# First loads reordered, the rotary table in eight DMAs, six stack DMAs issued by ScalarE, in a two-block transformer step on eight cores

## What was changed

The first loads are issued in another order: modulation weights and batch 0's tokens first. The 384 KB load of `w` becomes three of 128 KB (q, k, and v with output), each with a semaphore of its own, and `regroup`, which copies the q and k weights, runs once for q and once for k. The 512 KB rotary table, one DMA before, becomes four DMAs for q and four for k, with separate semaphores. Of batch 0's 15 stack DMAs, six (two of the four groups of query rows in each of three parts) are issued by ScalarE (`stack_too`) instead of SyncE. The other nine, and all of batches 1 to 3, stay on SyncE. The late loads for the experts, issued ahead of batch 0's stack before, now come behind it. The places of nearly all stages of the kernel are new numbers, so the order on each engine changes throughout. The number of matmuls on zeros in block 0's table falls from 70 to 64. The arithmetic is unchanged.

The diff, with most of the lists of places left out:

```diff
@@ -225,8 +225,8 @@
     oT = sb("oT", [P, 2, S])
     y = sb("y0", [P, 2, S])
 
-    in_c, in_first, in_mod, in_vec, in_ident, in_w, in_rope, in_mask = (
-        sem("in_" + n) for n in "c first mod vec ident w rope mask".split())
+    in_c, in_first, in_mod, in_vec, in_ident, in_wq, in_wk, in_w, in_rope, in_rope_k, in_mask = (
+        sem("in_" + n) for n in "c first mod vec ident wq wk w rope rope_k mask".split())
     in_x = [sem(f"in_x{b}") for b in range(B)]
     columns_set, first_ready, firstps, half_tanh, silu_half, gated, modps, dve_mod, setps, ready_d, power_set, s_zero, s_ones = (
         sem(n) for n in "columns_set first_ready firstps half_tanh silu_half gated modps dve_mod setps ready power_set zero ones".split())
@@ -234,7 +234,7 @@
      s_rs, s_nrm, s_oT, s_oTc, s_wo, s_y, s_yT, s_add, s_raw, s_agg, s_bo, s_keep) = (
         sem(n) for n in ("mom rstd xhat xT hT qk rope sum hi lo v vc S max ST exp pv pvc bt nT nTc rs nrm oT oTc wo y yT "
                          "add raw agg bo keep").split())
-    s_stack, s_wqk, still_set = sem("stack"), sem("wqk"), sem("still_set")
+    s_stack, s_wqk, still_set, s_stack_too = sem("stack"), sem("wqk"), sem("still_set"), sem("stack_too")
     s_row = [sem(f"row{q}") for q in range(NQ)]
 
     projbank, pvbank = g.bank[0], g.bank[3]
@@ -242,27 +242,46 @@
     stbank = g.bank[6:8]
     END = B - 1
 
-    def stacked(b):
-
-        return (b + 1) * SPLIT * (1 + QUAD) * 16
+    OF = ((2, 1), (0, 1), (2, 3))
+    SHARE = 2
+
+    def query_rows(eng, p, part, of_q, n, moved):
+        at = part * GROUP + n * DH0
+        eng.dma_start(apart[at:at + DH0, p, :, n, :].bitcast(F32),
+                      halves[n * GROUP:(n + 1) * GROUP, of_q, :].bitcast(F32)).then_inc(moved, 16)
+
+    def stacked(eng, b):
+
+        eng.wait_ge(s_stack, ((b + 1) * SPLIT * (1 + QUAD) - SPLIT * SHARE) * 16)
+        if b == 0:
+            eng.wait_ge(s_stack_too, SPLIT * SHARE * 16)
 
     def sync(sp):
         tokens = I["x"].rearrange("b (j p) d -> b p j d", p=P)
         loads = [(cT[:, :, :], I["cT"].rearrange("l p b -> p l b"), in_c),
                  (wmod[:, 0, 0:FIRST, :].rearrange("p j e -> p (j e)"), I["wmod"][0, :, 0:FIRST * D], in_first),
                  (g.x[:, 0:T, :], tokens[0], in_x[0]), (g.ident[:, :], I["ident"], in_ident),
-                 (w[:, :, :].rearrange("p m e -> p (m e)"), I["w0"], in_w), (g.vec[:, :], I["vec"], in_vec),
-                 (rope[:, :, :].rearrange("p m s -> p (m s)"), I["rope0"].rearrange("(r n) m s -> n r (m s)", n=QUAD), in_rope),
+                 (w[:, 4:6, :].rearrange("p m e -> p (m e)"), I["w0"][:, 4 * D:6 * D], in_w), (g.vec[:, :], I["vec"], in_vec),
+                 (w[:, 0:2, :].rearrange("p m e -> p (m e)"), I["w0"][:, 0:2 * D], in_wq),
                  (turned[:, :], I["vec"][:, 0:4].rearrange("(r n) m -> n r m", n=QUAD), in_rope), (g.x[:, T:2 * T, :], tokens[1], in_x[1]),
                  (mask32[:, :, :], I["mask0"][:, 0:2, :], in_mask), (g.x[:, 2 * T:3 * T, :], tokens[2], in_x[2]),
                  (g.x[:, 3 * T:4 * T, :], tokens[3], in_x[3]),
                  (wmod[:, 0, FIRST:, :].rearrange("p j e -> p (j e)"), I["wmod"][0, :, FIRST * D:], in_mod),
-                 (wmod[:, 1, :, :].rearrange("p j e -> p (j e)"), I["wmod"][1], in_mod)]
+                 (wmod[:, 1, :, :].rearrange("p j e -> p (j e)"), I["wmod"][1], in_mod),
+                 (w[:, 2:4, :].rearrange("p m e -> p (m e)"), I["w0"][:, 2 * D:4 * D], in_wk)]
 
         def load(n):
             def stage(_, p):
                 dst, src, arrived = loads[n]
                 sp.dma_start(dst, src).then_inc(arrived, 16)
+            return stage
+
+        def load_rope(of_k, arrived):
+            def stage(_, p):
+                by_group = I["rope0"].rearrange("(r n) m s -> n r m s", n=QUAD)
+                for n in range(QUAD):
+                    sp.dma_start(rope[n * GROUP:(n + 1) * GROUP, 2 * of_k:2 * of_k + 2, :],
+                                 by_group[n, :, 2 * of_k:2 * of_k + 2, :]).then_inc(arrived, 16)
             return stage
 
         def load_late(_, p):
@@ -275,13 +294,12 @@
             after(sp, s_zero, p)
             after(sp, s_S, b - 2, 12)
             after(sp, s_ST, b - 2, 12)
-            for part, (of_q, of_k) in enumerate(((2, 1), (0, 1), (2, 3))):
+            for part, (of_q, of_k) in enumerate(OF):
                 sp.dma_start(dense[part * GROUP:(part + 1) * GROUP, p, :, :].bitcast(F32),
                              halves[:, of_k, :].bitcast(F32)).then_inc(s_stack, 16)
                 for n in range(QUAD):
-                    at = part * GROUP + n * DH0
-                    sp.dma_start(apart[at:at + DH0, p, :, n, :].bitcast(F32),
-                                 halves[n * GROUP:(n + 1) * GROUP, of_q, :].bitcast(F32)).then_inc(s_stack, 16)
+                    if b or n < QUAD - SHARE:
+                        query_rows(sp, p, part, of_q, n, s_stack)
 
         def row(q):
             def stage(b, p):
@@ -291,26 +309,29 @@
             return stage
 
         return (
-            (load(0), 0, (0,)),
-            (load(1), 0, (1,)),
-            (load(2), 0, (7,)),
-            (load(3), 0, (2,)),
-            (load(4), 0, (6,)),
-            (load(5), 0, (3,)),
-            (load(6), 0, (4,)),
-            (load(7), 0, (5,)),
-            (load(8), 0, (9,)),
-            (load(9), 0, (8,)),
-            (load(10), 0, (11,)),
-            (load(11), 0, (10,)),
-            (stack, 0, (15, 18, 22, 28,)),
-            (row(0), 0, (16, 21, 26, 31,)),
-            (row(1), 0, (17, 23, 27, 32,)),
-            (load(12), 0, (12,)),
-            (row(2), 0, (19, 24, 29, 33,)),
-            (load(13), 0, (13,)),
-            (row(3), 0, (20, 25, 30, 34,)),
-            (load_late, 0, (14,)),
+            (load(0), 0, (2,)),
+            (load(1), 0, (0,)),
+            (load(2), 0, (1,)),
+            (load(3), 0, (6,)),
+            (load(4), 0, (11,)),
+            (load(5), 0, (13,)),
+            (load(6), 0, (5,)),
+            (load(7), 0, (10,)),
+            (load(8), 0, (4,)),
+            (load(9), 0, (14,)),
+            (load(10), 0, (7,)),
+            (load(11), 0, (3,)),
+            (stack, 0, (17, 21, 25, 31,)),
+            (row(0), 0, (19, 24, 29, 34,)),
+            (row(1), 0, (20, 26, 30, 35,)),
+            (load(12), 0, (15,)),
+            (row(2), 0, (22, 27, 32, 36,)),
+            (load(13), 0, (16,)),
+            (row(3), 0, (23, 28, 33, 37,)),
+            (load_late, 0, (18,)),
+            (load(14), 0, (8,)),
+            (load_rope(0, in_rope), 0, (9,)),
+            (load_rope(1, in_rope_k), 0, (12,)),
...
         def proj_k(b, p):
             after(pe, s_rope, b, 4, 2)
+            if b == 0:
+                after(pe, s_wqk, 1)
             for j, m in enumerate(("k", "kr")):
                 last = nc.tensor.matmul(projbank[:, j * S:(j + 1) * S], wqk[:, MAT0[m], :], hT[:, p, :], start=True,
                                         stop=True)
@@ -371,6 +394,8 @@
 
         def proj_v(b, p):
             after(pe, s_rope, b, 4)
+            if b == 0:
+                pe.wait_ge(in_w, 16)
             for t in range(T):
                 last = nc.tensor.matmul(projbank[:, t * P:(t + 1) * P], hT[:, p, t * P:(t + 1) * P],
                                         w[:, MAT0["v"], :], start=True, stop=True)
@@ -380,7 +405,7 @@
             def stage(b, p):
                 quad, k = at // 3, at % 3
                 if at == 0:
-                    pe.wait_ge(s_stack, stacked(b))
+                    stacked(pe, b)
                     if b == 0:
                         pe.wait_ge(ready_d, 1)
...
             (first_modulations, 0, (16,)),
-            (xT, 0, (15, 25, 38, 104,)),
-            (proj_q, 0, (18, 26, 39, 108,)),
-            (out_bias, 0, (27,)),
-            (proj_k, 0, (22, 28, 60, 112,)),
-            (proj_v, 0, (23, 36, 76, 138,)),
-            (scores(0), 0, (41, 78, 115, 171,)),
-            (scores(1), 0, (42, 79, 120, 172,)),
-            (scores(2), 0, (43, 83, 121, 176,)),
-            (scores(3), 0, (44, 84, 125, 177,)),
-            (scores(4), 0, (45, 88, 130, 182,)),
...
-            (stay_warm, 0, (0, 1, 2, 3, 4, 5, 6, 7, 8, 9, 10, 11, 12, 13, 14, 17, 19, 20, 21, 29, 30, 31, 32, 33, 34, 35, 37, 40, 48, 49, 52, 55, 62, 67, 73, 74, 77, 90, 110, 111, 139, 148, 158, 164, 165, 215, 225, 237, 241, 244, 255, 264, 276, 278, 282, 288, 290, 291, 293, 294, 295, 300, 305, 307, 310, 311, 313, 314, 317, 319,)),
+            (xT, 0, (13, 31, 54, 106,)),
+            (proj_q, 0, (17, 32, 70, 111,)),
+            (out_bias, 0, (21,)),
+            (proj_k, 0, (19, 34, 77, 118,)),
+            (proj_v, 0, (20, 39, 102, 140,)),
+            (scores(0), 0, (43, 81, 115, 170,)),
+            (scores(1), 0, (44, 84, 122, 171,)),
+            (scores(2), 0, (45, 85, 125, 175,)),
+            (scores(3), 0, (46, 88, 128, 176,)),
+            (scores(4), 0, (48, 92, 130, 181,)),
```

(207 more changed lines are left out.)

356 lines of the change are left out of this document (118 added, 238 removed).

## The program it belongs to

```python
# x: (32, 256, 128); L0_c, L1_c: (32, 128); wmod: (128, 768)
mod = (_silu(L0_c) @ L0_wmod).reshape(32, 6, 1, -1)
sa, ca, ga, sb, cb, gb = ...                     # shifts, scales, gates; |gate| >= 0.25
h = _layernorm(x) * (1 + ca) + sa
x = x + ga * _L0_attn_ref(h, ...)                # the change acts at the start of this one
h = _layernorm(x) * (1 + cb) + sb
x = x + gb * _L0_ffn_ref(h, ...)                 # top-1 of 8 experts
mod = (_silu(L1_c) @ L1_wmod).reshape(32, 6, 1, -1)
...
x = x + ga * _L1_attn_ref(h, ...)                # gated linear recurrence
x = x + gb * _L1_ffn_ref(h, ...)                 # two layers: local attention and GEGLU

def _L0_attn_ref(x, Wq, bq, Wk, bk, Wv, bv, Wo, bo):   # 16 heads of 8, window 128
    q = apply_rope(proj(Wq, bq)) * 8 ** (-0.5)
    k = apply_rope(proj(Wk, bk))
    v = proj(Wv, bv)
    scores = jnp.einsum('bhqd,bhkd->bhqk', q, k)
    scores = jnp.where((rel > 0) | (rel < -128), -jnp.inf, scores)
    probs = jax.nn.softmax(scores, axis=-1)
    out = jnp.einsum('bhqk,bhkd->bhqd', probs, v)
    return jnp.einsum('bsd,ed->bse', out, Wo) + bo
```

## Where the time went without the edit

| | us |
|---|---|
| median of 3 runs | 410.24 (409.46 to 412.83) |
| the profiled execution, its own time | 409.23 |
| its span on the slowest core (core 7) | 407.5 |
| spans of all cores | 398.8 to 407.5 |
| PE busy in the span | 340.1 (83%) |
| DVE busy | 273.4 (67%) |
| ACT busy | 262.0 (64%) |
| POOL busy | 190.2 (47%) |

### One profiled run, no edit

The page is one execution under the profiler, slowest core; times in us unless marked ns, Lnnn a source line. Parts: engine busy times, 40 slices in busy tenths (PEclk is TensorE's granted clock), DMA queues, the critical chain, the costliest instruction groups (busy, mean ns, idle before and its releaser), DMA issues.

```text
span 407.5 us, 8456 instructions; the slowest of 8 cores (398.8 to 407.5 us)
## 1 busy us (share of the span) xinstructions
PE 340.1 (83%) x2968; PEld 252.8 (62%) x2968; DVE 273.4 (67%) x680; ACT 262.0 (64%) x632; POOL 190.2 (47%) x222
## 2 busy tenths in 40 slices
PE   4187788999999979978668689899989777999995
PEld 1154556666777657655455467678967555777884
DVE  3326655565866554577989999653698998855265
ACT  1130154365668675568879898989443799988832
POOL 3133145173435434244764866642455685635420
PEclk9565999999999995799989999999988999899999
DMA  5712020101000810001005003110012120011001
GB/s 109 173 44 74 6 71 29 62 2 68 13 2 7 264 29 0 1 2 39 13 15 168 14 2 101 41 41 2 14 39 80 45 60 2 2 40 40 2 2 51
DMA packets 16565, 18.03 MB, mean 44 GB/s; under 512 B 3730, under 2 KB 13196, under 8 KB 16524
## 3 DMA queue, kind: packets, MB, share of 16 engines
q1 hardware_dynamic: 16524, 17.49, 15.0%
HBM read 7.46 MB, written 0.52 MB: 20 GB/s over the span
## 4 chain that ended last, share of the span: by engine, by line
PE 43%; DVE 22%; issue 12%; POOL 8%; ACT 8%; DMA 4%; SPq 1%; DVEq 0%; POOLq 0%; ACTq 0%
DVE l_mx L2091 3%; PE bank L1942 3%; DMA x_tok<-in_x 3%; PE bank L1891 3%; DVE l_ss L2066 2%; DVE l_ra L2057 2%; PE bank L1835 2%; ACT l_probs L2306 2%; PE bank L439 2%; PE bank L1876 2%; PE bank L460 2%; DVE l_qkT L2083 2%; POOL l_qk L2201 2%; DVE l_rb L2061 2%; PE bank L175 2%
## 5 line engine op out<-in xcount | busy, mean ns | idle before, releaser
L2306 ACT ACTIVATE l_probs<-bank,l_negm,l_rn 128x128 f32<-128x128 f32 x128 | 56.7, 462 | 1.6 <-DVE l_negm L2095 1.4
L2217 POOL TENSOR_TENSOR l_probs<-l_probs,l_rec 128x512 f32<-128x512 f32 x32 | 33.5, 1056 | 34.5 <-DVE l_rec L2103 34.5
L728 POOL TENSOR_SCALAR_AFFINE_SELECT a_probs<-a_probs 128x512 f32<-128x512 f32 x48 | 29.9, 643 | 40.1 <-ACT a_probs L804 39.8
L2201 POOL TENSOR_TENSOR l_qk<-l_ra,l_rb 128x512 f32<-128x512 f32 x32 | 40.8, 1279 | 13.9 <-DVE l_rb L2061 13.8
L645 DVE TENSOR_REDUCE a_negm<-bank 128x2 fp32r<-128x512 f32 (+1 forms) x48 | 32.0, 687 | 15.4 <-PE bank L395 9.3
L1751 PE MATMUL bank<-l_wsplit,l_hsplit 128*128 128x512 f32 x96 | 31.2, 442 | 2.9 <-DVE l_rb L2061 2.6
L804 ACT ACTIVATE a_probs<-bank 128x512 f32<-128x512 f32 x48 | 26.8, 594 | 9.8 <-PE bank L439 9.5
L1805 PE MATMUL bank<-ident,l_qk 128*128 128x128 f32 x128 | 20.0, 278 | 15.7 <-DVE l_qkT L2083 14.6
L2091 DVE TENSOR_REDUCE l_mx<-bank 128x4 f32<-128x512 f32 x32 | 21.8, 681 | 13.9 <-PE bank L1835 13.8
L1805 PEld LDWEIGHTS bank<-ident,l_qk 128*128 128x128 f32 x128 | 14.2, 141 | 21.0 <-issue 9.5
L2306 ACT ACTIVATION_READ_ACCUMULATOR l_probs<-bank,l_negm,l_rn 128x1 f32 x128 | 26.7, 209 | 0.0
(11 more groups left out here) (271 smaller groups left out, 953.9 us busy)
## 6 DMA issues: line engine op xcount, KB each, us to landing
l_hv<-l_hsplit SPq DMA_DIRECT2D x8, 256.0 KB, 2.4
l_ve<-l_v SPq DMA_DIRECT2D x8, 256.0 KB, 3.2
a_k_dense<-a_qk_halves SPq DMA_DIRECT2D x12, 128.0 KB
a_q_apart<-a_qk_halves SPq DMA_DIRECT2D x48, 32.0 KB
l_wqkv<-in_wqkv SPq DMA_DIRECT2D x2, 768.0 KB, 5.4
l_hs<-l_h SPq DMA_DIRECT2D x8, 128.0 KB, 2.0
l_ve<-l_v SPq DMA_DIRECT2D x8, 128.0 KB, 3.1
l_w<-in_w SPq DMA_DIRECT2D x2, 341.0 KB, 5.0
```

Source lines behind the costliest of these rows:

```text
L728: nc.gpsimd.affine_select(heads, heads, [[0, QUAD], [later, P]], ALU.is_ge, 0.0, base=0, channel_multiplier=-later).then_inc(s_keep, 1)
L2201: nc.gpsimd.tensor_tensor(qk[:, p, c, :, :], ra[:, c % 2, :, :], rb[:, c % 2, :, :], ALU.add).then_inc(s_sum, 1)
L2217: nc.gpsimd.tensor_tensor(probs[:, c, :, :], probs[:, c, :, :], rec[:, p, c, :].unsqueeze(2).to_broadcast([P, PAIRS, P]), ALU.mult).then_i ...
L2306: last = nc.scalar.activation(probs[:, c, k, :], sbank[c % 2][:, k * P:(k + 1) * P], ACT.Exp, bias=negm[:, p, c, k:k + 1], scale=rn[:, p, ...
```

## Expected

Until 44 us loads, then batch 0's serial chain, were taken to bind, with TensorE binding behind the scores. From 410.2 us, 14 us of earlier start less 2 taken back gave 398 us, range 391 to 407.

## Measured

Faster: a run takes 3.1% less time than it did.

The changed kernel takes 398.01 us (median; 394.64 to 402.50) against 409.85 before: 11.8 us less. The ratio is 0.9693, 95% interval 0.9608 to 0.9777, which is 9.1 to 16.1 us less. Medians take in every run, and ratios leave out those in a slower state that the chip shows at times (here 402.50), so the two differ a little. The profiled execution took 394.64 us; its span is 392.9.

The account below looks back on a forecast made before the run.

Parts of the forecast that it names:

- rival account: Follow-up theory on engine order: new DMAs with the old places would start scores early but stay at 405 us or more.
- The step on the tokens: First loads: batch 0's tokens, behind one 128 KB load, arrive near 6 us; VectorE had started on them at 15.35.
- The step on the rotation: Start of batch 0: projections near 9 us, k rotation near 15.5 instead of 25.29, a gain of about 9.5 us.
- The step on the stack: Batch 0's stack: six DMAs on ScalarE beside SyncE take about 4.5 us off its issue.
- The sum: Whole kernel: scores some 14 us earlier, 2 us taken back by displaced scores, 410.2 - 14 + 2 = 398 us.
- The way to the other side: Later blocks: half clock or local-attention waits from the new order eat the gain, about 413 us; slower 0.06.

## Review

### Why the prediction was right

**The main cause.** The gain is the earlier start of batch 0's scores. They begin at 31.3 us instead of 43.6 (medians of the eight cores), 12.3 us earlier, and the kernel takes 11.8 us less (398.01 against 409.85). From the scores' start on, the kernel needs about as long as before: 363.4 us to the end of the slowest core's span in the profiled execution before (44.14 to 407.5), and 361.3 after (31.55 to 392.9). In the kernels that undo parts of the change the time follows the start: with the loads put back alone the scores start at 41.1 and the kernel takes 405.84; with the places of before and the new DMAs, 33.3 and 399.60; with the new places alone, 42.8 and 408.74. In all but one of the kernels measured, the gains at the start and in time agree within 1.7 us. The exception is the changed kernel with one DMA for the rotary table: its scores start 3.7 us later than in the changed kernel, but its time, 399.60 us, cannot be told from the change's.

**Which part makes it.** The first loads make about two thirds: with them put back the kernel takes 7.8 us more. The stack's split is next: with all 15 of its DMAs on SyncE the kernel took 401.39 us, 3.4 more, though its ratio's interval (0.9708 to 0.9874) overlaps that of the change (0.9608 to 0.9777). The new places bring 1.6 us beside the new DMAs by the medians (399.60 without them), which the intervals do not resolve (0.9688 to 0.9789 without them), and nothing that shows without the DMAs (ratio 0.9978, 0.9945 to 1.0011). In the order of before, batch 2's projection stands ahead of batch 0's scores on TensorE, and holds them until 34.35 us with the stack issued by 26.75; the new places put it behind. So the rival account, that the new order of the engines makes the gain or is needed to keep it, fell.

**The step on the tokens** forecast their arrival near 6 us; VectorE started on them at 5.64. The size is right, but that the two agree is luck, as it was not the tokens' arrival that set this start. In VectorE's new order the condition vectors stand ahead of them. Their load, issued third now, released ScalarE at 3.81; ScalarE was done with them at 5.32, and VectorE took them at 5.35, ahead of the tokens. On four of the eight cores they landed at 4.85 to 5.14, VectorE idled for ScalarE's work on them (1.10 us on one of these), and the tokens' turn came only at 6.68 to 6.96. With the new DMAs and the places of before, VectorE started on the tokens at 5.16 to 5.27 on all cores. The prediction had no term for the condition vectors. It also held that the tokens alone would not do, since weights and rotary table were wanted too. For the weights that was shown: in the kernel before, with only the tokens moved from eighth to third, they arrived by 5.42 and the scores started 1.6 us earlier, since the projection weights landed only at 16.35. The time was 409.42 us as against 411.41, with ranges that overlap.

**The step on the rotation** forecast projections from 9 us on and the k rotation near 15.5, held by the table's second half. The projections started at 11.27 and the k rotation at 16.42, and what held it was not the table: both rotations waited for TensorE (0.85 and 2.17 us), whose projections of 2.08 us each ran at a granted clock of 0.50. This is the step with the wrong reason. The size came out near, 8.9 us gained instead of 9.5, as the chain on TensorE happened to end about when the table was forecast to land, which is luck too. The projections' forecast start, near 9 us, was missed by 2.3 us.

With one 512 KB DMA for the table, in the new order, the first rotation did wait for a load, until 16.31 us, 11.1 after the table's issue. The Trainium skill, "DMA: Bandwidth & Descriptors", section "Why a DMA increments its semaphore by 16 and not by 1", says that a DMA is spread over the largest number of engines up to 16 that divides the slowest dimension of both sides. An estimate by that rule: the single DMA, whose source has 4 as its outer dimension, would use 4 engines and each of the eight, with 32 rows, all 16. The traces agree as far as they go: the eight of 64 KB landed in 2.9 us at the median, and with the single DMA the mean busy share of the 16 DMA engines was 0.28 and 0.22 from 15 to 17 us, about a quarter, with other loads under way too. They do not show which engines either used, and the wait might have been for the small table of biases issued behind it.

**The step on the stack** forecast 4.5 us less of issue; it was 4.3 (10.94 to 6.67 us). The forecast took the gap between the last issue and the first scores as unchanged, and its size nearly is: 3.54 us before (40.60 to 44.14) and 4.06 after (27.49 to 31.55). But two changes cancel in it, and the prediction had a term for neither. Before, the scores stood behind batch 2's projection on TensorE:

```profile
...
42.92 1.13 PE L361 MATMUL bank<-a_hT,a_wqk 128*128 128x256 f32 x4 [0.66 <-ACT a_hT L778]
...
```

With the new places they stand ahead of it and wait for the stack's transfers. The gap is then 1.7 to 1.8 us on all cores with all 15 DMAs on SyncE, whether the loads are old or new, but 3.6 to 4.7 us in the changed kernel with its split. So the split's own share of the earlier start is only about 2 of the 4 us. What delays the landing was not isolated. The Trainium skill says, on the page "DMA: Bandwidth & Descriptors" in "Issuing engines are not separate DMA queues", that DMAs issued by several engines run on the same 16 DMA engines and that a second issuer saves only the time of issue; the trace agrees in that the split shortened the issue and not the landing behind it.

**The sum.** A gain of 14 us at the start and 2 taken back gave 398; measured were 12.6 at the start on the slowest core (8.8 up to the end of the split into halves, 4.3 of issue, less 0.5 by which the gap behind the issue grew) and some 0.5 to 0.8 taken back, less than the runs resolve. Both terms were too large by about 1.4 us, and that cancels, so the hit on 398.01 is in part luck. That the later work keeps the head start was right: TensorE is busy for 36.49 of 40 us from 60 to 100 us, as against 36.40.

**The way to the other side**, waits and clock drops in the later blocks, did not come. The new places do move things there. From the first scores to the first transposes for the local attention it takes 141.6 us before (44.14 to 185.73) and 133.7 after (31.55 to 165.25); with the new places alone it takes 137.2 (43.69 to 180.88). But the local attention gives it back, for a reason that no run isolates: its last projection starts 325.4 us behind the first scores before, 326.3 after, and 328.3 with the new places alone.

### What to carry to other kernels

Look for the one event before which nothing large can run, and count every load that it needs: moving the first of them up brought the scores' start forward by 1.6 us, while giving all of them their place in the order of need, in pieces with semaphores of their own, made some 8 us of time. Where the engines behind that event are nearly full, a microsecond of earlier start is about a microsecond of time, even with the old order of work behind it. A second issuing engine shortens the issue of many small DMAs, but look at the gap between the last issue and the consumer too: it was 4.1 us with the split here and 1.8 without it. And look at what stands ahead of the consumer in its engine's order, as that gap was 3.5 us before any split, when other work stood there. An input that arrives as forecast is no sign that anything waited for it: ask the trace what the engine behind it waited for last.

### What the runs showed of the hardware that was not expected

The start may have room left. Busy time by stretch (length; PE, PEld, DVE, ACT, POOL; then the granted clock of TensorE, DMA share, GB/s), first in the changed kernel and then in the one with the new DMAs and the old places:

```profile
5.80:8.10 2.30, 0.07 (x2) 0.04 (x1) 1.33 (x7) 0.65 (x1) 0.69 (x1) 0.97 0.93 208
8.10:14.00 5.90, 4.66 (x13) 2.97 (x13) 2.60 (x14) 1.11 (x2) 1.39 (x2) 0.50 0.87 174
```

```profile
5.80:8.10 2.30, 0.76 (x6) 0.39 (x4) 1.43 (x8) 0.66 (x1) 0.69 (x1) 1.00 0.89 202
8.10:14.00 5.90, 3.54 (x17) 1.97 (x15) 2.64 (x12) 1.44 (x5) 0.70 (x1) 1.00 0.84 147
```

In the changed kernel TensorE does 13 matmuls on zeros at the start, then idles for 2.23 us until 8.07, and from there it has a clock of 0.50, the lower of its two levels, 1.2 GHz: the four matmuls of a projection take 2.08 us. In the other kernel it does 15, idles for 1.54 us until 7.74, and keeps 1.00, 2.4 GHz, up to 14 us: the same projection takes 1.13 us. The Trainium skill, "TensorE: Matmul & The Clock Gate", section "What's actually happening", says that the array is throttled to half rate by default and that activity releases it. The traces show both rates, but not what decides between them here. The length of that idle time alone does not: on the other cores of the changed kernel it is 1.25 to 3.68 us, and their clock from 8.1 to 14 us is 0.53 to 0.75, while it is 1.00 on all eight cores of the other kernel.

The k rotation started at 13.44 us there and at 16.42 in the changed kernel. Some 1.6 us of this lie ahead of the first projection (9.66 against 11.27), where the condition vectors go ahead of the tokens and two matmuls on zeros ahead of the modulations; most of the rest are the projections at the lower clock. So the new places lose about 3 us at the front and win more than that back by letting batch 0's scores go ahead of batch 2's projection. A kernel with both was not tried.
